# Patch tower with a routed expert layer: the orders of four engines laid anew, and two expert tiles begun inside the last quarter

## The chip, the cores and the metric

The kernel runs on one core of a Trainium2 chip, in fp32 throughout. The metric is the device time of one execution in microseconds (us); lower is better. Times "from the span's start" are positions in one profiled execution.

## The reference, cut to what matters

```python
# patches: 5 x 3 channels, 16 x 16 pixels, 128 images of 64 x 64 -> 2048 tokens of 128
h = layernorm(conv(concat([x, 4 shifted copies])) + b, 1e-3) * gamma + beta
h = h @ dense_w + dense_b
# attention inside each image: 16 tokens, 8 heads of 16
q, k, v = split(h @ w_qkv.T);  a = softmax(q k^T / 4) v
h = layernorm(h + a @ w_o.T)
# router: softmax over 4 groups and over 4 experts of each; the best two, the second
# only where the first two together stay under 0.9; tw = group weight * expert weight / 2
out = 0
for e in range(16):
    out += tw[:, e] * ((silu(h @ W1[e]) * (h @ W3[e])) @ W2[e])   # 128 -> 512 -> 128
h = layernorm(h + out)
```

The kernel sends each token only to the experts whose weight isn't zero (at most four).

## The kernel before, in words

**Front.** The 2048 tokens are worked in four quarters q = 0 to 3 of 512 tokens. For each quarter TensorE does the convolution (`conv(q, chunks)`, eight chunks of eight instructions, L1128), the transpose of the normalized patches (`norm_back`), keys, values and queries (L1198, L1201, L1206), the scores (`scores(q)`, L1227, 64 instructions), eight fills of transposed values (`value_fills`, L1239), the transpose of the exponentials (`probs_back`), the context (L1257, 64 instructions), its transpose (`context_back`), the attention output on top of the residual (`attention_out`, L1270), the transpose of the normalized rows (`x1_turned`), the router (L1285) and the counts of tokens per expert (`counts`, L1296, L1297). `keep_clock(n)` (L1163) is n products whose result nobody reads. VectorE has the statistics and the root (`patch_stats`, `attention_stats`, `scales`), the softmax, and the routing: `router_logits`, `router_ranks`, `router_select`, `router_weights` and `list_places`, which ends in `idx[q]` (L915), the place in the expert lists of each of the quarter's rows. ScalarE empties PSUM, applies the normalizations and the exponentials. Between ScalarE and TensorE lies a transfer: `blocks(q)` on the SyncE queue (L344) and, for q = 0 and 1, half of it on GpSimd (L460), spreads keys and values into block form. GpSimd then scatters the rows into lists in HBM, 16 indirect transfers a quarter (`scatter`, L476), strictly in order of q.

Every engine's order is written out by hand, at the end of its block: one list of calls each for TensorE, ScalarE and VectorE. An instruction waits on semaphores, and all that is behind it on its engine waits too. Quarters overlap only as far as these lists let them. In the kernel before one call, `scales(0, 2 * TPQ)`, takes the root of patches and attention together, and nothing of the experts begins before the last quarter's rows are normalized: `early_tiles` (the table of ten tiles known to be full after two quarters, `EARLY = 10`) comes after `attention_stats(3)`.

**Experts.** 40 tiles of 128 rows. For a tile, SyncE loads the rows and their weights from the lists (`load_tile`, L374 and L375), TensorE transposes them (`x_transpose`, L1406), VectorE copies them out (`put_xt`, L1009), `up` (L1416, 16 instructions) takes them to 1024 columns with weights that ScalarE has copied ahead (`bring_weights`, L686), ScalarE takes the SiLU (L681), VectorE multiplies (`gated`, L1013), `down` (L1423, 8 instructions) goes back to 128, VectorE scales (L1068) and GpSimd adds the rows into HBM sums (`add_results`, L500). The first eight steps are written out on SyncE, ScalarE and VectorE; the others run in a loop. Tile k + 2 is loaded once tile k has been transposed.

Tiles 0 to 9 need only the scatters of quarters 0 and 1. From tile 10 on, SyncE waits for all scatters, for `table_ok` and for 16 fillers behind the lists' ends (`fill_tail`): in steps u = 1 to 4 of the first eight SyncE issues two after each tile's loads (L386), and ScalarE one in each step u = 0 to 7 (L697). They need `tail_row_ok`, VectorE's last instruction of `list_places(3)`. SyncE loads tile 0 at `early_ok`. TensorE and ScalarE begin tile 0 once all expert weights are in (`w_in`; the last five are issued behind `blocks(3)`, L323). At the end the two sums are loaded, added, normalized and stored.

## Time and profile before

| | us |
|---|---|
| median of 3 runs (lowest to highest) | 312.9 (312.62 to 315.28) |
| the profiled execution's own time | 313.32 |
| its span | 311.6 |
| TensorE matmul busy in the span | 257.7 (83%) |
| VectorE, ScalarE, GpSimd busy | 147.1, 126.5, 155.5 |
| mean clock granted to TensorE | 0.91 of full |

The span is what the profile covers, 1.7 us less than the execution's own time. A busy TensorE here includes `keep_clock`, and matmuls at half clock, which take twice as long. PE is TensorE's matmul, PEld its weight load, DVE VectorE, ACT ScalarE, POOL GpSimd, SP SyncE; SPq and ACTq are their queues. The clock is given as a share of full speed: 1.00 is 2.4 GHz, 0.50 is 1.2 GHz.

### The profile page before, as it was taken

The numbers are of one execution on the slowest core, as the hardware profiler recorded it, in microseconds if no ns is written. First come the engines' busy times: TensorE is split into PE (matmuls) and PEld (weight loads), VectorE is DVE, ScalarE is ACT, GpSimd is POOL, SyncE is SP. The second block draws the span as 40 slices with busy tenths as digits, with TensorE's granted clock in tenths as the row PEclk, the third lists the DMA queues.
The fourth block names the chain that finished last, engine by engine and source line by source line (L and its number), as shares of the span: only waits on it lengthen the run. The fifth ranks groups of instructions, "written<-read, shape, count | busy, mean of one in ns | idle before, by whom it ended". The sixth has DMA issues, their size and how long they took to land.

```text
span 311.6 us, 7260 instructions
## 1 busy us (share of the span) xinstructions
PE 257.7 (83%) x2211; PEld 226.4 (73%) x2212; DVE 147.1 (47%) x552; ACT 126.5 (41%) x220; POOL 155.5 (50%) x182
## 2 busy tenths in 40 slices
PE   7588998997999697999878978899999999994000
PEld 7576786896779554876557968799999999994000
DVE  3212050063744365269995433345555555553085
ACT  1003247138124712640325545255665656650043
POOL 8400201530017731776777778786665666657030
PEclk9979999997799958797999999799999999998555
DMA  7989686850059705960133534355334433432813
GB/s 275 307 256 328 171 297 266 255 147 0 2 81 315 282 5 83 396 231 15 44 80 90 117 73 56 47 62 61 48 46 54 54 49 49 50 48 25 231 47 135
DMA packets 35134, 40.32 MB, mean 129 GB/s; under 512 B 10565, under 2 KB 29284, under 8 KB 34722
## 3 DMA queue, kind: packets, MB, share of 16 engines
q1 hardware_dynamic: 23728, 32.80, 34.4%
q0 software_dynamic: 8640, 5.63, 13.1%
q10 hardware_dynamic: 2738, 1.54, 1.8%
q8 instruction: 15, 0.25, 0.3%
q14 instruction: 13, 0.11, 0.1%
HBM read 27.99 MB, written 12.40 MB: 130 GB/s over the span
## 4 chain that ended last, share of the span: by engine, by line
PE 56%; DMA 16%; DVE 11%; ACT 7%; issue 3%; SPq 2%; ACTq 1%; POOL 1%; DVEq 0%; POOLq 0%
PE bank L1416 19%; PE bank L1423 8%; PE bank L1128 7%; DMA wqkv<-in_wqkv_t 6%; PE bank L1239 5%; DMA sums_odd<-kvblk,ids 4%; PE bank L1257 3%; ACT vblk L607 3%; DMA vblk<-lists 3%; PE bank L1227 2%; PE bank L1201 2%; PE bank L1153 2%; DMA wall<-sums_odd 2%; PE bank L1198 2%; PE bank L1406 1%
## 5 line engine op out<-in xcount | busy, mean ns | idle before, releaser
L476 POOL DMA_INDIRECT lists<-rows,idx x64 | 63.0, 985 | 55.6 <-DVE idx L915 37.1
L1416 PE MATMUL bank<-kvblk 128*128 128x128 f32 x640 | 79.9, 279 | 1.6 <-ACT kvblk L686 0.7
L1416 PEld LDWEIGHTS bank<-kvblk 128*128 128x128 f32 x640 | 76.0, 195 | 3.3 <-issue 2.4
L681 ACT ACTIVATE kvblk<-bank 128x512 f32<-128x512 f32 x40 | 23.9, 597 | 54.3 <-PE bank L1416 52.7
L686 ACT ACTIVATE kvblk<-wall 128x1024 f32 x40 | 42.2, 1057 | 6.8 <-issue 2.8
L1423 PE MATMUL bank<-wall,kvblk 128*128 x320 | 42.9, 277 | 0.7 <-DVE kvblk L1013 0.7
L1423 PEld LDWEIGHTS bank<-wall,kvblk 128*128 128x128 f32 x320 | 38.9, 192 | 1.3 <-issue 1.1
L500 POOL DMA_INDIRECT sums_even<-kvblk,ids x20 | 31.3, 1563 | 10.7 <-POOL waited L499 7.0
L500 POOL DMA_INDIRECT sums_odd<-kvblk,ids x20 | 31.5, 1573 | 8.8 <-issue 8.1
L1128 PE MATMUL bank<-wconv,wall 128*128 128x128 f32 (+2 forms) x256 | 32.5, 285 | 3.6 <-DMA wall<-in_xrim 3.6
L1128 PEld LDWEIGHTS bank<-wconv,wall 128*128 128x128 f32 (+2 forms) x256 | 31.3, 201 | 5.5 <-issue 5.5
L1013 DVE TENSOR_TENSOR kvblk<-kvblk,bank 128x512 f32<-128x512 f32 x40 | 27.5, 687 | 8.7 <-ACT kvblk L681 8.6
L1009 DVE COPY kvblk<-bank 128x128 f32<-128x128 f32 x40 | 11.7, 292 | 37.3 <-PE bank L1406 37.3
L607 ACT ACTIVATE vblk<-bank 128x512 f32<-128x512 f32 x32 | 19.1, 604 | 20.9 <-PE bank L1239 20.8
L1239 PEld LDWEIGHTS bank<-ident,kvblk 128*128 128x128 f32 x128 | 21.1, 248 | 6.7 <-ACT vblk L607 2.9
L1239 PE MATMUL bank<-ident,kvblk 128*128 128x128 f32 x128 | 23.9, 336 | 2.3 <-DMA kvblk<-kvT 1.6
L460 POOL DMA_DIRECT2D kvblk<-kvT x8 | 4.1, 524 | 40.3 <-issue 23.6
L769 DVE BATCH_NORM_STATS2 st6b<-bank 128x6 f32<-128x128 f32 x32 | 7.1, 285 | 32.5 <-PE bank L1128 31.6
L1068 DVE TENSOR_SCALAR kvblk<-bank,vblk 128x128 f32<-128x128 f32 x40 | 14.0, 351 | 6.1 <-DVE ids L1065 5.2
L499 POOL TENSOR_TENSOR waited<-mark 1x1 f32<-1x1 f32 x40 | 9.4, 235 | 13.8 <-DVE kvblk L1068 12.6
L1406 PE MATMUL bank<-ident,kvblk 128*128 128x128 f32 x40 | 11.1, 278 | 3.4 <-DMA vblk<-lists 3.4
L1163 PE MATMUL bank<-wqkv,ident 128*128 128x384 f32 x36 | 13.8, 527 | 0.0
(202 smaller groups left out, 308.1 us busy)
## 6 DMA issues: line engine op xcount, KB each, us to landing
wall<-in_wexp SPq DMA_DIRECT2D x16, 768.0 KB
wall<-in_xmain SPq DMA_DIRECT2D x3, 1536.0 KB, 6.7
kvblk<-lists SPq DMA_DIRECT2D x40, 64.0 KB
wall<-in_taps SPq DMA_DIRECT2D x2, 960.0 KB, 7.1
wall<-in_xmain SPq DMA_DIRECT2D x2, 768.0 KB, 9.0
wall<-in_xrim SPq DMA_DIRECT2D x4, 384.0 KB, 10.1
kvblk<-kvT SPq DMA_DIRECT2D x24, 64.0 KB
sums_odd<-filler SPq DMA_DIRECT2D x1, 1088.0 KB, 9.9
```

The costliest lines, as they stand in the source:

```text
L476: pool.indirect_dma_start(out=lists, out_offset=bass.IndirectOffsetOnAxis(ap=idx[:, q, n:n + 1].bitcast(U32), axis=0), in_=rows[:, q * TPQ ...
L500: pool.indirect_dma_start(out=sums[s], out_offset=bass.IndirectOffsetOnAxis(ap=ids[:, u:u + 1].bitcast(U32), axis=0), in_=yw[:, u, :], in_ ...
L607: ac.activation(vblk[:, 4 * f:4 * f + 4, :], VT[f % 2][:, :].rearrange("p (i d) -> p i d", d=D), ACT.Copy).then_inc(vt_act, 1)
L681: ac.activation(act[:, s, :], bank[2 * s][:, :], ACT.Silu).then_inc(act_ok, 1)
L686: ac.activation(wcur[:, s, :], wall[:, bass.ds(e * WEXP, 2 * HID)], ACT.Copy).then_inc(wc_ok, 1)
L1013: nc.vector.tensor_tensor(guT[:, s, :, :].rearrange("p c t -> p (c t)"), act[:, s, :], bank[2 * s + 1][:, :], ALU.mult).then_inc(gu_ok, 1)
L1068: nc.vector.tensor_scalar(yw[:, u, :], bank[5 + s][:, 0:D], meta[:, bass.ds((j * U + u) * META + e, 1)], float(G ** -0.5), ALU.mult, ALU.m ...
L1128: last = T.matmul(CONV[q][:, t * D:(t + 1) * D], xcol[0:k, s, ch, t * P:(t + 1) * P], wconv[0:k, ch, :], start=(ch == 0 and t == 0), stop= ...
L1239: last = T.transpose(VT[f % 2][:, (i % 4) * D:(i % 4 + 1) * D], kvblk[:, :, 0, i], ident[:, :])
L1406: T.transpose(bank[7][:, 0:P], xin[:, s, :], ident[:, :]).then_inc(xt_ps, 1)
L1416: last = T.matmul(bank[2 * s + c8 // HC][:, c8 % HC * P:(c8 % HC + 1) * P], wcur[:, s, c8 * P:(c8 + 1) * P], xT[:, s, :], start=True, stop ...
L1423: last = T.matmul(bank[5 + s][:, 0:D], guT[:, s, c4, :], wall[:, bass.ds(e * WEXP + 2 * HID + c4 * D, D)], start=(c4 == 0), stop=(c4 == HC ...
```

## The change

No arithmetic changes. The call lists of TensorE, ScalarE and VectorE are laid anew; the root is taken for patches and attention in calls of their own (`patch_scales`, `attention_scales`); `early_tiles` moves into quarter 2; tile 0 and tile 1 are transposed and taken up inside the last quarter; the table of the late tiles moves behind the first expert results. SyncE's load of tile 0 waits also for the last context. The waits that keep PSUM banks apart are set to fit. The number of `keep_clock` products goes from 18 to 20. The core of the diff (left out: the unchanged bodies of the late table, now `late_counts` and `late_table`, and waits that only name a bank):

```diff
             sp.wait_ge(early_ok, 1)
+            sp.wait_ge(ctx_ps, NQ)
             sp.wait_ge(scattered, 16 * K * TPQ * EARLY_QUARTERS)
             load_tile(0, 0, place_early)
...
 # ScalarE
             queries_out(0)
-            patch_normed(1)
-            ac.wait_ge(zeros, 5)
-
-            normed(1)
-            values(0, range(0, 1))
-            exp_scores(0)
...
+            ac.wait_ge(zeros, 5)
+
+            values(0, range(0, 2))
+            patch_normed(1)
+            exp_scores(0)
+            values(0, range(2, 5))
+            normed(1)
+            probs_out(0)
...
+            attention_normed(2)
+            exp_scores(3)
             x1_turned_out(2)
-            exp_scores(3)
+            values(3, range(2, 4))
             probs_out(3)
+            values(3, range(4, 5))
             exp_logits(2)
+            values(3, range(5, 8))
             context_turned_out(3)
-            x1_turned_out(NQ - 1)
-            exp_logits(NQ - 1)
-            ac.activation(warm[:, 0:1], ident[:, 0:1], ACT.Silu)
...
             bring_weights(0, 0, expert_early)
             bring_weights(1, 1, expert_early)
-
+            x1_turned_out(NQ - 1)
+            exp_logits(NQ - 1)
+            ac.activation(warm[:, 0:1], ident[:, 0:1], ACT.Silu)
             silu_of(0, 0)
 # VectorE
+            patch_scales(0)
+            patch_scales(1)
             shift_scores(0)
             sum_probs(0)
             normalize_context(0)
-            patch_stats(2)
-            attention_stats(0)
-            dve.wait_ge(yn_ok, 2)
-            scales(0, 2 * TPQ)
...
+            attention_scales(0)
+            shift_scores(1)
+            sum_probs(1)
+            patch_scales(2)
+            router_logits(0)
+            router_ranks(0)
+            router_select(0)
+            normalize_context(1)
+            router_weights(0)
+            list_places(0)
+            attention_scales(1)
+            patch_scales(3)
+            router_logits(1)
+            router_ranks(1)
+            shift_scores(2)
+            router_select(1)
+            sum_probs(2)
+            router_weights(1)
+            list_places(1)
             early_tiles()
-            router_logits(NQ - 1)
-            router_ranks(NQ - 1)
+            normalize_context(2)
             dve.wait_ge(trow_ps, 1)
...
             nc.vector.tensor_copy(tmp4[:, 2:3], tile_no[:, :]).then_inc(early_ok, 1)
...
+            attention_scales(2)
+            shift_scores(3)
+            sum_probs(3)
+            router_logits(2)
+            router_ranks(2)
+            router_select(2)
+            router_weights(2)
+            list_places(2)
+            normalize_context(3)
+            attention_stats(3)
+            put_xt(0, 0)
+            dve.wait_ge(x1_ok, 3)
+            scales(0, TPQ)
...
+            last.then_inc(x1_dve, 1)
+            put_xt(1, 1)
+            router_logits(3)
+            router_ranks(3)
+            router_select(3)
+            gated(0, 0)
+            router_weights(3)
+            list_places(3)
...
-            results(0, expert_early)
+            results(0, expert_early, steps_too=range(0, 1))
+            late_counts()
+            results(0, expert_early, steps_too=range(1, 2))
+            table_column(late_no[:, 0:1], ends[:, :], full[:, :], early[:, 0:1])
+            results(0, expert_early, steps_too=range(2, 4))
+            late_table()
+            results(0, expert_early, steps_too=range(4, U))
 # TensorE
             conv(1, range(3, CH))
-            conv(2, range(0, 4))
 
             scores(0)
-            norm_back(1)
-            value_fills(0, range(0, 1))
...
+            value_fills(0, range(0, 2))
+            conv(2, range(0, 1))
+            value_fills(0, range(2, 4))
+            conv(2, range(1, 2))
             residual(0)
             residual_bias()
-            conv(2, range(4, 5))
+            value_fills(0, range(4, 5))
+            norm_back(1)
+            probs_back(0)
...
+            table_rows(1)
             context_back(2)
+            keep_clock(2)
             attention_out(2)
-            value_fills(3, range(0, 6))
+            value_fills(3, range(0, 2))
 
             scores(3)
...
             counts(2)
+            context(3)
+            keep_clock(3)
             context_back(3)
+            keep_clock(1)
             attention_out(3)
-            keep_clock(6)
-            x1_turned(NQ - 1)
-            keep_clock(2)
-            router(NQ - 1)
-            table_rows(1)
-            keep_clock(4)
-            counts(NQ - 1)
-            keep_clock(4)
...
-            pe.wait_ge(early_ok, 1)
             pe.wait_ge(w_in, 16 * E)
-            keep_clock(1)
             x_transpose(0, 0, 32)
+            keep_clock(2)
             up(0, 0)
             x_transpose(1, 1, 32)
-            table_rows(2)
...
+            keep_clock(5)
+            x1_turned(NQ - 1)
+            keep_clock(2)
+            router(NQ - 1)
+            up(1, 1)
+            keep_clock(3, 6)
+            counts(NQ - 1)
+            keep_clock(2, 6)
+            x_transpose(2, 0, 64)
+            pe.wait_ge(yw_ok, 1)
+            down(0, 0, expert(0, expert_early))
```

In the new order of TensorE `scores(2)` stands behind all of `conv(3)`, `x1_turned(1)` and `router(1)`; the order from `scores(0)` to `attention_out(0)` has five chunks of `conv(2)`; from there to `router(1)` it has the other three and all eight of `conv(3)`.

## Rows read from the trace of the kernel before

**Rows 1.** The page, part 2: clock granted to TensorE in 40 slices of the span.

```profile
PEclk9979999997799958797999999799999999998555
```

**Rows 2.** Chain that ended last, in the expert loop: start us, us, what.

```profile
241.24 1.79 PE bank L1416 x16
...
244.02 1.79 PE bank L1416 x16
```

**Rows 3.** Timeline of TensorE: slow context(1), two fills, keep_clock(4), counts(3), tile 10.

```profile
73.99 0.80 PE L1153 MATMUL bank<-ident,rows 128*128 128x128 f32 x4 [2.08 <-ACT rows L565]
...
77.29 3.64 PE L1257 MATMUL bank<-vblk,ppair 128*32 128x128 f32 x64
...
102.36 1.44 PE L1239 MATMUL bank<-ident,kvblk 128*128 128x128 f32 x8
103.64 0.60 PE L1153 MATMUL bank<-ident,rows 128*128 128x128 f32 x4
...
153.11 2.85 PE L1163 MATMUL bank<-wqkv,ident 128*128 128x384 f32 x8
...
157.19 0.43 PE L1296 MATMUL bank<-sel,before 128*128 128x64 f32 x2 [1.23 <-DVE sel L869]
...
196.04 0.33 PE L1406 MATMUL bank<-ident,kvblk 128*128 128x128 f32 x1 [1.98 <-DMA vblk<-lists]
...
197.81 3.38 PE L1416 MATMUL bank<-kvblk 128*128 128x128 f32 x16
```

**Rows 4.** Timeline of SyncE: the loads of tiles 3 and 10.

```profile
165.16 0.33 SPq L374 DMA_DIRECT2D kvblk<-lists  x1
...
193.05 0.34 SPq L374 DMA_DIRECT2D kvblk<-lists  x1
```

**Rows 5.** Timeline of ScalarE: its last filler.

```profile
189.47 0.34 ACTq L697 DMA_DIRECT2D lists<-filler  x1
```

**Rows 6.** Timeline of GpSimd: the first of quarter 3's 16 scatters.

```profile
166.16 0.99 POOL L476 DMA_INDIRECT lists<-rows,idx  x1 [0.25 <-issue]
```

**Rows 7.** Line L476: durations in ns (min/median/max), and landing.

```profile
L476 POOL DMA_INDIRECT lists<-rows,idx x64: 977/979/1253, 92.4 to 185.4; - x64
...
DMA to landing us min/median/max: 2.2/2.4/3.3
```

**Rows 8.** Chain that ended last, first quarter on TensorE, at full clock.

```profile
31.53 1.71 PE bank L1201 x2
...
34.10 8.04 PE bank L1128 x72
42.14 1.88 PE bank L1227 x64
...
58.16 1.05 PE bank L1183 x2
```

**Rows 9.** SyncE's blocks(3), and its last transfer's landing in the chain.

```profile
117.71 4.95 SPq L344 DMA_DIRECT2D kvblk<-kvT  x8
```

```profile
122.07 2.32 DMA kvblk<-kvT
```

**Rows 10.** VectorE's timeline: places of quarter 1; root and softmax; routing of quarter 2.

```profile
122.12 0.17 DVE L915 TENSOR_SCALAR idx<-place 128x16 int32<-128x16 f32 x1
122.89 0.89 DVE L769 BATCH_NORM_STATS2 st6b<-bank 128x6 f32<-128x128 f32 x4 [0.59 <-PE bank L1270]
...
126.47 0.16 DVE L802 SCALAR_TENSOR_TENSOR shift<-mvb,rstdb 128x4 f32<-128x4 f32 x1
...
131.81 0.70 DVE L809 TENSOR_REDUCE smax<-bank 128x32 f32<-128x512 f32 x1 [5.17 <-PE bank L1227]
...
136.29 0.24 DVE L832 TENSOR_TENSOR lg<-bank,br 128x80 f32<-128x80 f32 x1 [0.44 <-PE bank L1285]
...
144.65 0.17 DVE L915 TENSOR_SCALAR idx<-place 128x16 int32<-128x16 f32 x1
```

**Rows 11.** Window while the last weights arrive (us; busy of PE, PEld, DVE, ACT, POOL; clock; DMA share; GB/s).

```profile
123.00:138.00 15.00, 12.97 (x178) 11.20 (x178) 7.19 (x31) 8.17 (x17) 11.56 (x12) 0.80 0.95 337
```

More of the change, by code:

```diff
@@ L999, in _, with patch_scales @@
[L999 to L1005 removed]
+            def patch_scales(q):
+                patch_stats(q)
+                if q:
+                    dve.wait_ge(yn_ok, q)
+                scales(TPQ, 2 * TPQ)
@@ L1034, in _ @@
-            table_column(late_no[:, 0:1], ends[:, :], full[:, :], early[:, 0:1])
+                                        bank[3 - 2 * s][:, :], ALU.mult).then_inc(gu_ok, 1)
+            patch_scales(0)
+            patch_scales(1)
+            shift_scores(0)
+            sum_probs(0)
+            normalize_context(0)
+            attention_scales(0)
[5 more added lines that the diff above has]
+            router_select(0)
@@ L1336, in _ @@
             residual(0)
             residual_bias()
-            conv(2, range(4, 5))
+            value_fills(0, range(4, 5))
+            norm_back(1)
+            probs_back(0)
+            value_fills(0, range(5, 7))
+            values(1)
+            value_fills(0, range(7, 8))
+            keys(1)
+            queries(1)
+            context(0)
+            conv(2, range(2, 3))
             context_back(0)
-            conv(2, range(5, 6))
+            conv(2, range(3, 5))
             attention_out(0)
-            conv(2, range(6, CH))
@@ L1351, in _ @@
+            context_back(1)
             norm_back(2)
-            conv(3, range(0, 1))
-            keys(2)
             conv(3, range(1, 2))
             values(2)
-            queries(2)
-            residual(1)
-            residual_bias()
-            counts(0)
-            context_back(1)
-            conv(3, range(2, 3))
-            attention_out(1)
-            conv(3, range(3, CH))
-            value_fills(2, range(0, 6))
-            scores(2)
-            value_fills(2, range(6, 8))
@@ L1368, in _ @@
-            x1_turned(1)
-            norm_back(3)
-            probs_back(2)
-            router(1)
-            keys(3)
-            context(2)
-            values(3)
-            queries(3)
+            attention_out(1)
+            conv(3, range(2, 4))
+            keys(2)
+            conv(3, range(4, CH))
+            x1_turned(1)
+            queries(2)
             residual(2)
             residual_bias()
-            counts(1)
+            router(1)
+            scores(2)
+            norm_back(3)
@@ L1379, in _ @@
+            value_fills(2, range(0, 2))
+            values(3)
+            keys(3)
+            queries(3)
+            value_fills(2, range(2, 4))
+            counts(1)
+            value_fills(2, range(4, 6))
+            probs_back(2)
+            value_fills(2, range(6, 8))
+            context(2)
+            table_rows(1)
             context_back(2)
+            keep_clock(2)
             attention_out(2)
-            value_fills(3, range(0, 6))
+            value_fills(3, range(0, 2))
@@ L1448, in steps @@
                     down(i, s, e_down)
[L1450 to L1451 removed]
+            steps(0, expert_early, steps_too=range(1, 3))
+            table_rows(2)
+            steps(0, expert_early, steps_too=range(3, U))
             pe.wait_ge(table_ok, 1)
```

210 lines of the change are left out of this document (99 added, 111 removed).

## Prediction

> **What bounds the kernel now.** I read the page first: TensorE is busy for 83% of the span, so its queue is the first suspect, but slices 10, 11, 15, 16, 17 and 19 of its clock row, all in the front, show 5 to 8 tenths of full speed, and slice 26 shows 7 [rows 1]. The chain of waits comes next. From tile 10 to the end it is TensorE alone, one `up` and one `down` every 244.02 - 241.24 = 2.78 us, 30 tiles, and then sums and normalization [rows 2]. None of this changes. So the end of the program moves with one event: the start of `up(10)`, at 197.81 now [rows 3].
>
> Read backwards from there: tile 10 was late by its transfer (1.98 us of idle before its transpose at 196.04), SyncE issued that load at 193.05, and the last filler before it had left ScalarE at 189.47 [rows 3 to 5]. SyncE begins the series of tiles with fillers at tile 3, at 165.16 [rows 4]. So from tile 3's load to `up(10)` there are 197.81 - 165.16 = 32.65 us of loads, fillers and steps. Tile 3's load comes 7.97 us behind `counts(3)` at 157.19 [rows 3, 4]. All in front of `counts(3)` is the front.
>
> In the front no engine is full. TensorE waits for ScalarE or VectorE (2.08 us ahead of the transposes at 73.99), then falls to half clock: the 64 instructions of `context(1)` take 3.64 us, where the scores, as many, took 1.88 at full clock [rows 3, 8]. The change touches just this.
>
> **Prices.** At full clock a chunk of `conv` is 8.04/9 = 0.89 us and eight instructions of the residual the same; `scores` 1.88 and `context` taken as the same; `values` 1.71; the residual's bias 1.05 [rows 8]. Two fills take 103.64 - 102.36 = 1.28, so one 0.64; a `keep_clock` 2.85/4 = 0.71 [rows 3]. Keys, queries, attention output and router have 512 columns or eight instructions each, and I take 0.9; a group of four transposes 0.5; counts 0.5 (all estimates from the rows next to them). On VectorE the root with its statistics is 126.63 - 122.89 = 3.75, `shift_scores` two passes of 0.70, so 1.4, `sum_probs` 1.1 (an estimate from that), and the routing from logits to places, with `normalize_context` in it, 144.82 - 136.29 = 8.5, of which the last 4.1 lie behind `router_select` (an estimate from the split of that stretch) [rows 10]. A scatter comes every (185.4 - 166.16)/15 = 1.283 and lands 2.4 later [rows 6, 7]. `blocks` takes SyncE 4.95 and lands 2.32 later [rows 9].
>
> **Part 1: quarter 0.** `conv(1)` ends at 34.10 + 5 x 0.89 = 38.6. Four chunks of `conv(2)` no longer stand ahead of `scores(0)`; the block transfers, not started earlier, allow it at some 39.2 (an estimate: SyncE and GpSimd begin them near 34.3, half of 4.95 plus 2.32). From there to the end of `attention_out(0)` TensorE's list holds: scores and context 3.8, eight fills 5.1, five chunks and the residual 5.3, bias 1.05, values 1.7, keys, queries, attention output 2.7, three groups of transposes 1.5. Sum 21.2, end 60.4. ScalarE's and VectorE's parts fit beside it, since a fill or a chunk stands behind each of their inputs.
>
> **Part 2: quarter 1.** To `router(1)` the list holds scores and context 3.8, eight fills 5.1, eleven chunks and two residuals 11.6, two biases 2.1, values 1.7, keys, queries, attention output and two routers 4.5, five groups of transposes 2.5, counts 0.5: 31.8, end 92.2. VectorE in this time: from 60.4 root 3.75, softmax 2.5 with 0.6 for the exponential, `patch_scales(2)` 3.75, routing of quarter 0 8.5: first places at 79.5. Splitting the root costs VectorE one more root per quarter, some 2.3 us twice; it is hidden as long as TensorE has chunks left, and it would cost that much where it has none.
>
> **Part 3: quarter 2.** Keys leave TensorE 7.8 us before 92.2; blocks(2) follows: 84.4 + 0.8 + 5.0 + 2.3 = 92.5, so TensorE waits 0.3. Scores, transposes, eight fills, values, keys, queries, counts and probabilities are 12.0: 104.5. `list_places(1)` is done near 103.6 (counts(1) at 101.5, and 2 us). The early table then costs nothing on TensorE's path, where it took VectorE 3 us of the last quarter. Context 1.9, normalization 0.8, transposes 0.5, two `keep_clock` 1.4, output 0.9 bring `attention_out(2)` to 111.0. blocks(3) may go when the last fill of quarter 2 is out, at 104.7, and lands at 112.0.
>
> **Part 4: the last quarter.** Two fills, scores: 115.2. Then VectorE's shift 1.4, exponential 0.6, and on TensorE six fills 3.8, two groups of transposes, router, residual, bias, counts 4.4, less what overlaps: `context(3)` runs from 124 to 126, held at its end by `router_select(2)`. VectorE does places of quarter 2 until 127 and only then normalizes; three and one `keep_clock` 2.85 with transposes and output end at 130.3. Before, places(2) stood ahead of the statistics in the same way.
>
> **Part 5: tile 0.** The new wait on the context costs 126 + 1 for SyncE's registers + 3.0 (193.05 to 196.04 [rows 3, 4]) = 130.0. The scatters of quarter 1 cost more: 103.6 + 0.9 + 16 x 1.283 = 125.0, landed 127.4, transposed at 131.5. Behind this `put_xt(0)` VectorE has the root, 2.4, and the rows' normalization, 1.4: 135.5. TensorE spends the time on two `keep_clock`, `up(0)` (1.79 [rows 2]) and five `keep_clock`: 131.6 + 1.4 + 1.8 + 3.6 = 138.4; so here `keep_clock` is late by 3 us. Transposes and copy 1.2, two `keep_clock` in it, router 2.3 in all: 141.4. VectorE's logits, ranks and select 3.8: 145.3. `up(1)` lies under it. `counts(3)` starts at 145.3, where it was 157.19. The weights: their last five took about 15 us from 123 to 138 at 0.95 of the transfers' capacity, behind blocks(3) issued until 122.7 [rows 9, 11]; now they start near 110 and are in at 126, before 131.5. Cover 5 us.
>
> **Part 6: to tile 10.** SyncE loads tile 3 once `tail_row` is written. Before, this was free (7.97 behind counts). Now it decides: `gated(0)` 0.7, weights and places 4.1, 0.2: 5.0 behind, at 150.3. `down(0)` waits for the same instruction (`yw_ok`), 3 us of idle. The fillers are as before, so `up(10)` = 150.3 + 32.65 = 183.0. The last scatter: quarter 2's end at 127 + 0.9 + 20.5 = 148.4, quarter 3's start at 151 and land at 174; the last filler leaves at 150.3 + 24.3 = 174.6 and lands later, so the fillers still decide. `up(10)` comes 14.8 us earlier. GpSimd's backlog of additions was gone long before the end and will be.
>
> **The sum.** 313.3 (the profiled execution) - 14.8 = 298.5 at full clock. Part 5 and 6 each have 1.2 to 3 us of idle, and in quarter 2 there are gaps near 1 us at 104 and 111. Before, an idle of 2.08 led to half clock, which doubled 1.9 of context [rows 3]. One such stretch where TensorE is on the path costs some 1.9 to 3.4; I add 1.5, about half of it: **300.0**. The profiled execution lies 0.4 above the median of the runs shown, less than the sum can tell.
>
> **A rule weighed.** Scatters ran beside a VectorE at work and took 977 to 1253 ns, median 979 [rows 7]; so VectorE does not hold them up here. The Trainium skill (SBUF — State Buffer, "Who interferes with whom") says the opposite of what the change needs: a VectorE instruction in a two-port mode, or one with two SBUF inputs beside a GpSimd one that reads SBUF, takes the pair of ports that it shares with GpSimd for its whole length, and the other is blocked until then. The change puts the first 32 scatters under VectorE's densest stretch. As a mechanism of this kernel, were each scatter to take the longest of these rows, 1.25 in place of 0.98, quarter 1's 16 would end 4.3 us later and tile 0, `counts(3)` and `up(10)` with them: 304.
>
> **Rivals.** (a) Half clock as often as before: three stretches on TensorE's path, of 2.5 us each on top of 298.5: 306. For it: six slices of the front below full clock now [rows 1]. Against: chunks, fills and `keep_clock` stand in the gaps. (b) Scatters held up by VectorE, 1.25 each: 304. Against it the median of 979 ns [rows 7]. (c) The gain stays in the front: `up(10)` is held by the scatters. It takes the last places, or the 64 scatters in line, to come no earlier: 166.16 to 185.4 is now set by quarter 2's scatters, not by places [rows 6, 7]. Were quarter 2's places to come at 143 again, time 312. Against: 16 us of room. (d) Slower: `put_xt(0)` stands ahead of the last root, so tile 0's load is now in the path of the last quarter. If places(1) come as late as now, 122.3 [rows 10], the scatters land at 146.1, tile 0 is transposed at 150.2, `counts(3)` follows 13.8 behind at 164, and `up(10)` 37.7 behind that, at 201.7: 317. It decides from tile 0 at 146.3 on, that is places(1) at 118.4, 15 us behind my sum. Against: TensorE's own list up to there is 65 us long and would need 15 of idle.
>
> **How the numbers follow.** Forecast 0.60, its own range 296 to 303. (a) 0.18, (b) 0.05, (c) 0.07, (d) 0.07; 0.03 is left for less than 296. The range for 8 in 10 takes in (a), (b) and the bounds: 293 (no `keep_clock` on the path, part 5's 3 us back, and keys to counts at the rows' shortest) to 307. About 1% is what a measurement of this kernel can tell from no change. Faster by over that: 0.86; within: 0.07; slower: 0.07.
>
> **What would show it.** In the profile after: attention_out(0) ending near 60, first places near 79.5, places(1) near 104, tile 0's transpose near 131, `counts(3)` near 145, SyncE's tile 3 some 5 us behind it, and 32 to 33 us from there to `up(10)`. If `up(10)` minus tile 3's load is not 32 to 33, part 6 is wrong; if `counts(3)` is later than 150, the lists have waits that my sums miss; if tile 0 is held by weights, part 5 is wrong.

## The result

The changed kernel takes 299.8 us (median of 5, 294.33 to 300.85), the kernel before 312.9 (5 runs, 312.62 to 316.34): ratio 0.943, interval 0.9325 to 0.9539. All ratios and intervals here and below go by the fast runs alone (those within 1.5% of the fastest of the same kernel, of the change's five 294.33 and 297.72), while the medians take in every run, which is why 0.943 is below 299.8/312.9 = 0.958. The forecast was 300.0. The profiled execution is the fastest of the five, 294.33 us with a span of 292.6, and that of the kernel before, with 313.32, is close to its median: the profiles below account for a gain of 19.0 us, the medians differ by 13.1, and the difference is the spread between executions of the change. In this profile `up(10)` starts at 180.78, 17.0 us earlier than in [rows 3], where 14.8 had been forecast.

First the profile's clock row, which answers to [rows 1]. Of the six slices of the front that the forecast named (10, 11, 15, 16, 17 and 19) none is below full clock any more; slice 3 is at 7 in both kernels, and a new stretch stands at slices 21 and 22.

```profile
PEclk9979999999999999999968999999999999999555
```

Then windows of the two kernels between `attention_out(0)` and `attention_out(2)`, and from there to `counts(3)` (columns as in [rows 11]). Before:

```profile
60.00:122.00 62.00, 55.87 (x524) 44.92 (x523) 29.96 (x131) 26.44 (x55) 18.82 (x18) 0.89 0.43 124
122.00:158.00 36.00, 30.87 (x255) 22.66 (x254) 25.79 (x124) 12.69 (x24) 25.58 (x26) 0.86 0.47 160
```

After:

```profile
59.00:109.00 50.00, 48.35 (x523) 40.01 (x522) 37.17 (x174) 24.94 (x54) 24.19 (x24) 1.00 0.57 170
109.00:144.00 35.00, 32.60 (x292) 25.15 (x291) 22.90 (x100) 14.17 (x26) 24.40 (x25) 1.00 0.51 166
```

The first line of each is nearly the whole result. TensorE issues the same count of instructions (524 and 523) in 50 us in place of 62. Of these 12 us, 55.87 - 48.35 = 7.5 are busy time, nearly all of it clock: 0.89 before, 1.00 after. The other 4.5 are idle time, 6.1 before and 1.7 after. VectorE's work in the stretch grows from 30.0 to 37.2, since routing and the early table have moved into it. The second lines differ by 1 us only.

TensorE's timeline of the change, at the places that answer to [rows 3]:

```profile
38.53 1.95 PE L1265 MATMUL bank<-kvblk,qpair 128*32 128x128 f32 x64 [0.56 <-DMA kvblk<-kvT]
...
58.65 1.06 PE L1308 MATMUL bank<-wo,ctxT 128*128 128x128 f32 x8
...
108.64 1.05 PE L1308 MATMUL bank<-wo,ctxT 128*128 128x128 f32 x8
...
128.08 1.16 PE L1308 MATMUL bank<-wo,ctxT 128*128 128x128 f32 x8
130.18 0.30 PE L1452 MATMUL bank<-ident,kvblk 128*128 128x128 f32 x1 [0.94 <-DMA vblk<-lists]
...
133.51 3.39 PE L1194 MATMUL bank<-wqkv,ident 128*128 128x384 f32 x10
136.74 0.60 PE L1184 MATMUL bank<-ident,rows 128*128 128x128 f32 x4
...
143.40 0.43 PE L1337 MATMUL bank<-sel,before 128*128 128x64 f32 x2 [0.15 <-DVE sel L875]
...
149.10 2.07 PE L1469 MATMUL bank<-wall,kvblk 128*128 x8 [3.60 <-DVE yseed L1074]
150.96 3.62 PE L1462 MATMUL bank<-kvblk 128*128 128x128 f32 x16
...
178.97 0.33 PE L1452 MATMUL bank<-ident,kvblk 128*128 128x128 f32 x1 [0.92 <-DMA vblk<-lists]
...
180.78 2.02 PE L1462 MATMUL bank<-kvblk 128*128 128x128 f32 x16 [0.33 <-issue]
```

and SyncE's loads of tiles 3 and 10, with ScalarE's last filler between them [rows 4, 5]:

```profile
148.80 0.33 SPq L374 DMA_DIRECT2D kvblk<-lists  x1
...
176.69 0.34 SPq L374 DMA_DIRECT2D kvblk<-lists  x1
```

```profile
172.79 0.34 ACTq L703 DMA_DIRECT2D lists<-filler  x1
```

In the kernel before, the four calls of `attention_out` start at 61.47, 90.67, 121.41 and 142.17. So `up(10)` moved by 61.47 - 58.65 = 2.8 up to `attention_out(0)`, by 9.95 from there to `attention_out(2)` (59.94 before, 49.99 after), by 1.0 from there to `counts(3)`, and by 3.2 behind it: 37.38 us from `counts(3)` to `up(10)`, 40.62 before. The sum is 17.0.

The one stretch of half clock left between `scores(0)` and the end of the expert loop follows the 3.60 us of idle ahead of `down(0)`: that `down` takes 2.07 and the next `up` 3.62, where the later ones take 1.06 and 1.95.

### The profile page after: what moved, and what is told of

Read it like the earlier page. It is cut to its first block, busy times and chain, and to the rows that moved or that the text cites. A ratio compares the mean times of both kernels' runs of the same rounds, so it can differ in the third digit from the quotient of the medians.

```text
span 292.6 us, 7287 instructions
## 1 busy us (share of the span) xinstructions
PE 246.5 (84%) x2215; PEld 220.5 (75%) x2216; DVE 149.3 (51%) x574; ACT 124.6 (43%) x220; POOL 155.4 (53%) x182
## 4 chain that ended last, share of the span: by engine, by line
PE 55%; DMA 17%; SPq 7%; DVE 7%; issue 6%; POOL 4%; ACT 2%; ACTq 1%; DVEq 0%; POOLq 0%
PE bank L1462 20%; PE bank L1469 10%; DMA wqkv<-in_wqkv_t 6%; PE bank L1159 4%; PE bank L1277 4%; POOL lists L477 4%; DMA vblk<-lists 3%; DMA wall<-sums_odd 3%; PE bank L1237 2%; SPq L344 2%; PE bank L1194 2%; PE bank L1265 2%; DMA kvblk<-kvT 2%; PE bank L1184 2%; PE bank L1452 1%
## 5 line engine op out<-in xcount | busy, mean ns | idle before, releaser
L1469 PE MATMUL bank<-wall,kvblk 128*128 x320 | 43.8, 281 | 4.3 <-DVE yseed L1074 3.6
L1469 PEld LDWEIGHTS bank<-wall,kvblk 128*128 128x128 f32 x320 | 40.0, 197 | 5.2 <-issue 5.1
L501 POOL DMA_INDIRECT sums_odd<-kvblk,ids x20 | 31.5, 1574 | 8.6 <-issue 6.7
L1277 PEld LDWEIGHTS bank<-ident,kvblk 128*128 128x128 f32 x128 | 20.4, 254 | 4.3 <-issue 3.2
L1277 PE MATMUL bank<-ident,kvblk 128*128 128x128 f32 x128 | 22.4, 315 | 0.3 <-DMA kvblk<-kvT 0.3
L1194 PE MATMUL bank<-wqkv,ident 128*128 128x384 f32 x40 | 14.4, 490 | 0.0
L1452 PE MATMUL bank<-ident,kvblk 128*128 128x128 f32 x40 | 11.2, 280 | 3.0 <-DMA vblk<-lists 3.0
(202 smaller groups left out, 297.9 us busy)
```

Of the source, the lines that this page charges most:

```text
L501: pool.indirect_dma_start(out=sums[s], out_offset=bass.IndirectOffsetOnAxis(ap=ids[:, u:u + 1].bitcast(U32), axis=0), in_=yw[:, u, :], in_ ...
L1194: T.matmul(bank[b][:, 0:3 * D], ident[:, :], wqkv[:, :], start=True, stop=True)
L1277: last = T.transpose(VT[f % 2][:, (i % 4) * D:(i % 4 + 1) * D], kvblk[:, :, 0, i], ident[:, :])
L1452: T.transpose(bank[7][:, 0:P], xin[:, s, :], ident[:, :]).then_inc(xt_ps, 1)
L1469: last = T.matmul(bank[5 + s][:, 0:D], guT[:, s, c4, :], wall[:, bass.ds(e * WEXP + 2 * HID + c4 * D, D)], start=(c4 == 0), stop=(c4 == HC ...
```

## The experiments

Each kernel is the changed one with one edit, unless it says otherwise. Ratios are to the kernel before, measured beside it. The kernels came in three sets: the first four on one chip, the next four and the last four on another. The first and the last set have the unchanged change in them; the second has none, so its kernels can be held against the change only by their ratios, and the change itself has 0.943, 0.945 and 0.955 in its three measurements.

**The change again.**

> The changed kernel unchanged, beside the others on one chip. Its five runs spanned 294.3 to 300.9 us, its granted clock 0.927 to 0.950; the profiled one had a single stretch at half clock, 148.4 to 155.0. Clock theory: the longer runs have one or two more such stretches, so time and mean clock go together, some 3 us for each 0.01 to 0.02. Rival: the time varies by transfers, at the same clock. Expected 294 to 301, ratio 0.94 to 0.96.

Measured: 296.49 us (6 runs, 294.49 to 299.53), ratio 0.945 (0.9396 to 0.9503). In this set mean clock and time don't go together: 0.935 with 294.53 us, 0.945 with 297.97. So the clock is not all that spreads the runs. It isn't free of blame either: in the first measurement the three slowest runs (299.8 to 300.85 us) are those with the lowest clocks, 0.927 to 0.931, against 0.946 and 0.950 in the other two. In this profile `counts(3)` is at 144.73, tile 3's load at 150.20 and `up(10)` at 181.36. It also has a stretch of half clock in the front that the first profile of the change doesn't have, in `scores(2)`, which took 1.95 us there:

```profile
90.95 3.57 PE L1265 MATMUL bank<-kvblk,qpair 128*32 128x128 f32 x64
```

`counts(3)` stands 86.4 us behind `attention_out(0)` here, 84.8 in the first profile.

**The rings alone: nothing of the experts inside the last quarter.** The early table and both tiles go back behind the last normalization, as in the kernel before; the new orders of the quarters stay.

```diff
 # VectorE
-            early_tiles()
             normalize_context(2)
...
             attention_stats(3)
-            put_xt(0, 0)
...
-            put_xt(1, 1)
+            early_tiles()
             router_logits(3)
...
 # TensorE
+            keep_clock(4)
             counts(NQ - 1)
+            keep_clock(4)
+            pe.wait_ge(early_ok, 1)
+            pe.wait_ge(w_in, 16 * E)
+            keep_clock(1)
+            x_transpose(0, 0, 32)
+            up(0, 0)
```

> New orders for the quarters, but the table of early tiles and tiles 0 and 1 stand where they were: after the last normalization and after counts(3). SyncE theory (up(10) follows tile 3's load by 32 us, and that load follows tail_row or tile 1's transpose): no tile 0 in front of the last root, early table 3.2 back on the path, so counts(3) near 142 to 143 as in the changed kernel, tile 0 transposed near 145, tile 3 loaded near 149 to 150, up(10) near 181 to 182: 295 to 298, within 1% of the changed kernel. Rival (the two tiles begun inside the last ring are the gain): 5 us or more behind the changed kernel, 301 to 304.

Measured: 296.79 us (295.25 to 298.41), ratio 0.946 (0.9415 to 0.9508): the same as the change. Its TensorE in the profile, tile 0, `up(0)`, the first two `down` with the `up` between them, and tile 10:

```profile
145.80 0.27 PE L1443 MATMUL bank<-ident,kvblk 128*128 128x128 f32 x1
...
146.46 2.05 PE L1453 MATMUL bank<-kvblk 128*128 128x128 f32 x16 [0.38 <-DVE kvblk L978]
...
152.53 1.06 PE L1460 MATMUL bank<-wall,kvblk 128*128 x8
153.42 1.95 PE L1453 MATMUL bank<-kvblk 128*128 128x128 f32 x16
...
180.04 0.33 PE L1443 MATMUL bank<-ident,kvblk 128*128 128x128 f32 x1 [1.98 <-DMA vblk<-lists]
```

Its `attention_out(0)` is at 59.38, 0.7 us later than in the change, and measured from there tile 0 is transposed 14.9 us later and `down(0)` 2.7 us later (93.15 against 90.45 behind). Yet tile 10 is transposed only 0.3 us later (120.66 against 120.32), since it waits for something else: ScalarE's last filler leaves at 173.43 here and at 172.79 there, and SyncE's load of tile 10 follows at 177.19 and 176.69. The rings (the new orders of the quarters) bring the gain; of the two tiles begun early almost nothing reaches `up(10)`. Which part of the new orders does it, TensorE's list, ScalarE's, VectorE's or the root taken in two calls, was not taken apart, but for the four chunks of `conv(2)` below.

**The two tiles alone: old ring orders.** The kernel before, with the new end of the last quarter and the early table in quarter 2.

```diff
 # the kernel before, VectorE
                 attention_stats(q)
+                if q == NQ - 1:
+                    put_xt(0, 0)
...
+                if q == 2:
+                    early_tiles()
...
 # TensorE, behind attention_out(3): the new end, as in the change
+            x_transpose(0, 0, 32)
+            keep_clock(2)
+            up(0, 0)
+            x_transpose(1, 1, 32)
```

> The old orders of the quarters with the new end: early table after quarter 2's root, tiles 0 and 1 begun inside the last quarter. My rival (d) of the prediction: with places(1) at 122 as before, the scatters land at 146, tile 0 is transposed at 149 to 150 and holds back the last root; counts(3) near 162 to 163, up(10) near 200: 315 to 317, slower than before by 0.5 to 1.3%. Tiles theory: two tiles of 2.8 us and 3.6 us of table come off: 305 to 308.

Measured: 316.07 us (12 runs, 312.28 to 323.95), ratio 1.005 (1.0007 to 1.0097): about half a percent slower than before. This is the mechanism of rival (d). Its profile shows places of quarter 1 on VectorE, then tile 0's transpose and `counts(3)` on TensorE:

```profile
121.52 0.17 DVE L916 TENSOR_SCALAR idx<-place 128x16 int32<-128x16 f32 x1
```

```profile
147.80 0.44 PE L1411 MATMUL bank<-ident,kvblk 128*128 128x128 f32 x1 [4.04 <-DMA vblk<-lists]
...
162.41 0.43 PE L1309 MATMUL bank<-sel,before 128*128 128x64 f32 x2
```

With places as late as in [rows 10], TensorE stands idle for 4.04 us until tile 0's rows are there, and the last root is queued behind `put_xt(0)`. `counts(3)` is 5.2 us later than before (157.19). Half of that is given back at once: tile 3's load stands only 5.4 us behind it, at 167.80, where it stood 7.97 behind [rows 3, 4], so it is 2.6 us later than before; the profiled execution, 315.74 us, takes 2.4 more.

**Both `up` behind `counts(3)`.** The `keep_clock` products take their places ahead of it.

```diff
             x_transpose(0, 0, 32)
-            keep_clock(2)
-            up(0, 0)
+            keep_clock(5)
+            pe.wait_ge(xt_ok, 1)
             x_transpose(1, 1, 32)
...
-            up(1, 1)
-            keep_clock(3, 6)
+            keep_clock(5, 6)
             counts(NQ - 1)
-            keep_clock(2, 6)
+            up(0, 0)
+            up(1, 1)
```

> The changed kernel with tiles 0 and 1 loaded and transposed where they are, but both up products behind counts(3), keep_clock in their places, and the first gated product behind tail_row. SyncE theory: they fit in the 3.6 us in which TensorE waits for tail_row, and gated(0) leaves the path of the places (0.7 us): tile 3's load and up(10) 0 to 1 us earlier, and TensorE not idle there, so no half clock at 149: 0 to 2 us faster than the changed kernel. Tiles theory: 3.6 us slower.

Measured: 296.67 us (294.61 to 299.93), ratio 0.9445 (0.9395 to 0.9495). No loss. `up(0)` runs at 152.96, `up(1)` at 156.15, and `up(10)` 32.7 us behind tile 3's load, where the change has 32.0. It says the same as the rings alone.

**Three `keep_clock` fewer.**

```diff
             x_transpose(1, 1, 32)
-            keep_clock(5)
+            keep_clock(2)
             x1_turned(NQ - 1)
```

> The changed kernel with two keep_clock in place of five ahead of x1_turned(3). Path theory: VectorE has quarter 3's rows at 134.6, TensorE turns them at 136.7 only because of keep_clock; with three fewer (2.1 us) it follows the rows, counts(3) and tile 3's load come 2 us earlier: 2 us faster than the changed kernel, 293 to 295 in the median. Rival (they pay for themselves by the clock): TensorE idles near 133 to 135, falls to half clock over router and up(1): no gain or 1 to 2 us slower.

Measured: 297.25 us (296.03 to 300.94), ratio 0.9474 (0.944 to 0.9508). In the profile `counts(3)` comes 83.0 us behind `attention_out(0)`, where the first profile of the change has 84.8: 1.8 us sooner (the three profiles of the change have 84.8, 86.4 and 84.5). But between tile 3's load and `up(10)` there are 35.0 us in place of 32.0, with half clock at 150 to 153 and 170 to 174. What was expected to be 2 us faster can't be told from the change.

**The seed of `yw` set early.** The instruction for which `down(0)` waited 3.60 us.

```diff
             put_xt(1, 1)
+            for n in range(2):
+                nc.vector.memset(yseed[:, n:n + 1], 0.0).then_inc(yw_ok, 1)
             router_logits(3)
```

> The changed kernel with the two memsets that free down(0) ahead of router_logits(3) in place of behind tail_row. TensorE no longer waits 3.6 us ahead of down(0), which then runs near 145.5; but put_xt(2), ahead of up(2), stands behind tail_row still. SyncE theory: tile 3's load stays 5.4 behind counts(3) and up(10) 31 to 33 behind that: the same time within 1 us. Rival (TensorE's idle of 3.6 us and the half clock that follows it are on the path): 3 to 5 us faster.

Measured: 298.8 us (295.75 to 302.26), ratio 0.9503 (0.9455 to 0.9552). The idle ahead of `down(0)` is gone, and 1.91 us of it come back one step later, where `up(2)` waits for `put_xt(2)`, which is queued on VectorE behind `list_places(3)`. This profile has two stretches of half clock in quarter 3, between 119.9 and 131 us, ahead of anything that was edited, and `counts(3)` comes 87.5 us behind `attention_out(0)`; so only what follows `counts(3)` is to be compared. From there to `up(10)` it takes 37.5 us, against 37.4, 36.6 and 36.9 in the three profiles of the change. No gain: this idle is not on the path as long as tile 3's load and the fillers are.

**SyncE's wait behind its load.** The wait for `tail_row` only in the steps in which SyncE issues fillers, so that tile 3's load doesn't stand behind it.

```diff
-                    if tails_too:
+                    if tails_too and SP_TAILS[u]:
                         sp.wait_ge(tail_row_ok, 1)
```

> The changed kernel with SyncE's wait for tail_row only in the steps that issue fillers, so that tile 3 is loaded ahead of it, near 137. SyncE theory: its series of loads and fillers from tile 4 on starts with the fillers at 148.1 in place of 150.5, so all loads from tile 4 to 10 come 2 to 2.5 us earlier, as long as ScalarE's last filler, which goes with TensorE's steps, comes too: 2 us faster than the changed kernel (median 294 to 295). Rival (TensorE or the scatters hold the steps): no difference; the last scatter lands near 171.5 and allows tile 10 from 172 on, so it does not hold.

Measured: 296.55 us (292.37 to 300.8), ratio 0.9403 (0.9344 to 0.9461). `up(10)` comes 35.8 us behind `counts(3)`, 0.9 to 1.6 less than in the three profiles of the change. Tile 10 now waits 1.79 us for its rows, behind a filler that leaves ScalarE at 174.08. The time alone doesn't settle it.

**ScalarE's fillers early.**

```diff
-ACT_TAILS = (1, 1, 1, 1, 1, 1, 1, 1)
+ACT_TAILS = (2, 2, 2, 2, 0, 0, 0, 0)
```

> The changed kernel with ScalarE's eight fillers two at a time in its first four steps, none in steps 4 to 7. Filler theory: tile 10 is loaded at 176.7 since the last filler left at 172.8; without it the load follows the transpose of tile 8 (174.0) or the last scatter's landing (171.5), so up(10) comes 2 to 2.5 us earlier, and the 1 to 2 us of idle ahead of it go: 2 us faster than the changed kernel. Rival: ScalarE's first steps get 0.7 us longer each and the tiles 1 to 4 later by as much, no gain.

Measured: 296.25 us (292.5 to 299.41), ratio 0.9449 (0.94 to 0.9498). `up(10)` comes 34.8 us behind `counts(3)`, 1.8 to 2.6 less than in the three profiles of the change, SyncE loads tile 10 at 172.18 in place of 176.69, and there is no idle ahead of its transpose any more. So the last filler did hold tile 10. The median moves by less than its spread.

**The change a third time, as yardstick of the last set.**

> The changed kernel once more, nothing edited, as the yardstick for the three others of this set on the same chip. If the spread of 294 to 300 us comes from when the inputs arrive, its profile shows attention_out(0) between 58 and 62, and counts(3) minus attention_out(0) is 84.5 +- 1 again, whatever the time is; if the spread comes from the clock, that difference varies by the length of the half-clock stretches instead.

Measured: 298.2 us (296.53 to 300.1), ratio 0.955 (0.9507 to 0.9592). The profile has `counts(3)` 84.5 us behind `attention_out(0)`, as expected for inputs that come late; the second profile, with 86.4, has shown that the distance isn't the same whatever the time. Its first scores:

```profile
40.35 1.95 PE L1265 MATMUL bank<-kvblk,qpair 128*32 128x128 f32 x64 [0.78 <-DMA kvblk<-kvT]
```

They are 1.8 us later than in the first profile of the change, and the execution took 296.53 in place of 294.33, 2.2 more. Where the 1.8 us arise can be read ahead of them. The first profile of the change, then this one, each with its window from 24 to 26 us (columns as in [rows 11]):

```profile
22.84 0.88 PE L1172 MATMUL bank<-wqkv,x1T 128*128 128x384 f32 x2 [1.58 <-DMA wqkv<-in_wqkv_t]
...
26.02 0.73 PE L1178 MATMUL bank<-bf,wqkv 128*128 128x1 f32 x6
```

```profile
24.00:26.00 2.00, 2.00 (x20) 2.00 (x19) 0.80 (x5) 0.87 (x4) 0.00 (x0) 1.00 1.00 412
```

```profile
22.81 0.95 PE L1172 MATMUL bank<-wqkv,x1T 128*128 128x384 f32 x2 [2.84 <-DMA wqkv<-in_wqkv_t]
...
27.61 0.73 PE L1178 MATMUL bank<-bf,wqkv 128*128 128x1 f32 x6
```

```profile
24.00:26.00 2.00, 2.00 (x11) 2.00 (x11) 0.00 (x0) 0.87 (x4) 0.00 (x0) 0.50 0.96 307
```

The weights are there at the same time. TensorE had run out of work earlier and waited longer for them, 2.84 us in place of 1.58, and what follows runs at half clock: 1.6 of the 1.8 us are clock, not input.

**Three edits together**: the early seed, the wait behind the load and ScalarE's early fillers.

> Three edits together: the seed's memsets ahead of the last router logits, SyncE's wait for tail_row only where it issues fillers, ScalarE's eight fillers at the first four steps. Theory (after counts(3) three things in turn hold tile 10: tile 3's load, the idle ahead of down(0), the last filler; taking one away shows the next): together up(10) starts 31.5 to 33 us behind counts(3), where it was 37.4 in the profile of the change and 35.8 and 34.8 with one edit; the last scatter of the last quarter, landed 24 to 25 us behind counts(3) plus SyncE's 4 us, is the next thing to hold it. Time 4 to 5 us under again2, ratio to it near 0.985. Rival (the time behind counts(3) is TensorE's own list, and the profiled differences were chance): up(10) 34 to 35 behind counts(3), time within 1.5 us of again2.

Measured: 294.33 us (291.75 to 295.64), ratio 0.9418 (0.9376 to 0.946). That is 3.9 us under the change of the same set, and the two intervals don't touch. Against the change's ratio in the first set, 0.945 (0.9396 to 0.9503), they do: that this version is faster than the change is likely, that it is so by 3.9 us is not shown. In the profiles `up(10)` comes 118.8 us behind `attention_out(0)`, against 121.4 to 123.0 in the three of the change, and 34.2 us behind `counts(3)`, less than with any one edit, though not the 31.5 to 33 expected: 34 to 35 was the figure of the rival, by which TensorE's own list sets this distance, while the time is that of the theory. Its TensorE shows how both can be:

```profile
142.83 0.43 PE L1337 MATMUL bank<-sel,before 128*128 128x64 f32 x2 [0.15 <-DVE sel L875]
...
144.78 1.06 PE L1469 MATMUL bank<-wall,kvblk 128*128 x8
147.74 2.79 PE L1462 MATMUL bank<-kvblk 128*128 128x128 f32 x16 [1.90 <-DVE kvblk L979]
150.32 0.42 PE L1452 MATMUL bank<-ident,kvblk 128*128 128x128 f32 x1
151.31 2.07 PE L1469 MATMUL bank<-wall,kvblk 128*128 x8 [0.57 <-DVE kvblk L983]
154.03 3.78 PE L1462 MATMUL bank<-kvblk 128*128 128x128 f32 x16 [0.64 <-DVE kvblk L979]
...
176.06 0.27 PE L1452 MATMUL bank<-ident,kvblk 128*128 128x128 f32 x1
...
177.06 1.95 PE L1462 MATMUL bank<-kvblk 128*128 128x128 f32 x16
```

Tile 10 is no longer waited for: its transpose at 176.06 has no idle ahead of it. TensorE itself is what `up(10)` now waits for. It stands idle for 1.90 us until `put_xt(2)`, queued behind the places, is done, and then works some 10 us at half clock, in which these two `up` and one `down` take 2.79 + 3.78 + 2.07 - 1.95 - 1.95 - 1.06 = 3.7 us more than at full clock.

**The four chunks ahead of `scores(0)` again.**

```diff
             conv(1, range(3, CH))
+            conv(2, range(0, 4))
 
             scores(0)
             value_fills(0, range(0, 2))
-            conv(2, range(0, 1))
             value_fills(0, range(2, 4))
-            conv(2, range(1, 2))
             residual(0)
...
             context(0)
-            conv(2, range(2, 3))
             context_back(0)
-            conv(2, range(3, 5))
+            conv(2, range(4, 5))
```

> The four chunks of conv(2) stand ahead of scores(0) again, everything else as in the change. They are 3.6 us of TensorE that must be done anyway, so what is lost is only the cover they gave to ScalarE's copies and VectorE's root. Part 1 of the prediction: scores(0) starts 3 us later (41.5), attention_out(0) 2 to 3.5 us later, and counts(3) by as much: time 2 to 3.5 us over again2. Rival (the order within quarter 0 does not matter, since VectorE's chain of roots sets the first quarters): attention_out(0) later by under 1 us and the time within 1 us of again2.

Measured: 300.39 us (297.73 to 302.99), ratio 0.96 (0.9549 to 0.965), 2.2 us over the yardstick with intervals that overlap. `scores(0)` starts at 40.70 without a wait, `attention_out(0)` at 59.27: 0.6 later than in the first profile of the change, 0.9 later than in the second, and 1.2 earlier than in the yardstick, which lost 1.6 us to half clock ahead of its `scores(0)`. In the profiles the order of quarter 0 is thus worth 1 us or less, as the rival had it; the time leans to the theory. It stays open between 0 and 3 us.

**No `keep_clock` at all.** Twenty products left out.

```diff
             context_back(2)
-            keep_clock(2)
             attention_out(2)
...
             context(3)
-            keep_clock(3)
             context_back(3)
-            keep_clock(1)
             attention_out(3)
...
             x_transpose(0, 0, 32)
-            keep_clock(2)
             up(0, 0)
             x_transpose(1, 1, 32)
-            keep_clock(5)
             x1_turned(NQ - 1)
-            keep_clock(2)
             router(NQ - 1)
             up(1, 1)
-            keep_clock(3, 6)
             counts(NQ - 1)
-            keep_clock(2, 6)
```

> All keep_clock matmuls of the change are left out: two behind context_back(2), four around context_back(3), nine around the first two tiles and the last router, five around counts(3). Theory of the prediction (they hold the clock, and stand on TensorE's path for at most 3 us): several slices of the clock row between 110 and 145 us fall to half, and each stretch costs 1.9 to 3.4 us where TensorE is on the path: counts(3) 2 to 5 us later behind attention_out(2), less up to 3 us for the filler work itself, time 0 to 4 us over again2. Rival (they are pure load on the path): counts(3) 3 us earlier, time 2 to 3 us under again2.

Measured: 295.01 us (293.31 to 298.49), ratio 0.9443 (0.9402 to 0.9484), 3.2 under the yardstick; the intervals don't touch. The clock does fall, in two stretches; the change has 1.00 in the first, and in the second until 148:

```profile
128.00:136.00 8.00, 6.03 (x30) 5.23 (x28) 5.21 (x26) 2.15 (x3) 6.17 (x7) 0.57 0.30 83
142.00:153.00 11.00, 6.02 (x32) 5.80 (x31) 6.89 (x33) 1.95 (x3) 8.62 (x10) 0.53 0.26 63
```

and `up(0)` takes 3.78 us in place of 1.95. Even so `counts(3)` comes 82.4 us behind `attention_out(0)` in place of 84.8, that is 2.3 sooner (84.5 and 86.4 in the other two profiles of the change). The clock that these products hold up is worth no more here than the time they stand in the way. Up to `up(10)` only part of this is left in the profile (120.97 us behind `attention_out(0)`, 121.4 to 123.0 in the three of the change). In the first set the change had the ratio 0.945, as this kernel has here. So that the products cost 3 us, as the medians of this one set say, is not shown; but no run shows a gain from them.

## Why the prediction was right, and where it missed

**The whole as one event.** That the end moves with `up(10)` held. From `up(10)` to the end of the span are 111.8 us, 113.8 before. The forecast had no term for these 2 us. Most of them are clock: at `up(10)` itself the kernel before ran at half clock, 3.38 us [rows 3], where the change takes 2.02, and over the 20 us from there its granted clock was 0.93, against 1.00 in the change.

**Parts 1 to 4.** TensorE's anchors came 0.7 to 2.0 us before their forecasts: `attention_out(0)` ended at 59.7 (forecast 60.4), `router(1)` at 91.2 (92.2), `scores(2)` started at 91.3 (92.5), places(1) were there at 102.1 (103.6), `attention_out(2)` ended at 109.7 (111.0), `scores(3)` at 113.2 (115.2), `attention_out(3)` at 129.2 (130.3). First places on VectorE: 79.5, as forecast. At `attention_out(2)` the forecast contradicts its own terms: 104.5 + 1.9 + 0.8 + 0.5 + 1.4 + 0.9 are 110.0, not 111.0, and 110.0 would have been the closer figure. Adding up TensorE's list at the prices of full clock gave each quarter to about 1 us because TensorE really is the bound there: busy for 48.35 of 50 us. The gain is in quarters 1 and 2, where TensorE waits less for its inputs and runs at full clock; what either would bring without the other, no run separates.

**Part 5.** Tile 0 was transposed at 130.2 (131.5), held by its transfer, the critical chain's `DMA vblk<-lists`, and not by weights; `counts(3)` was at 143.4 (145.3). "Here `keep_clock` is late by 3 us" has the right sign: without three products `counts(3)` came 1.8 us sooner, without any 2.3. What the forecast did not see is that the two tiles inside the last quarter, whose path it worked out in detail, bring no time that these runs can tell: without them the kernel has the ratio 0.946, with them 0.945.

**Part 6.** Tile 3's load stood 5.40 us behind `counts(3)` (forecast 5.0), `down(0)` idled 3.60 (3), and `up(10)` came 31.98 behind the load (32.65). That the fillers decide, and not the scatters, was right: the last one left ScalarE at 172.79 (174.6). ScalarE's early fillers confirm it, and the three edits together show what comes behind: TensorE, with the scatters close by (the last one starts at 167.52 there, and tile 10's load at 171.46).

**The size.** The profile's own sum, 313.3 - 17.0, gives 296.3; less the 2 us behind `up(10)` it is 294.3, the profiled execution. The 5.7 us between it and the forecast are three terms: the front, 2.2 us shorter at `up(10)` than the sum, these 2.0, and the 1.5 added for half clock. The last was to be one stretch: it came, behind the idle of `down(0)`, and cost 2.07 - 1.06 + 3.62 - 1.95 = 2.7 us of TensorE. How much of this reached `up(10)` is not shown; TensorE waited again for rows later, 1.14 us at 165.12 and 0.92 ahead of tile 10, so not all of it did. The stretch lies between `counts(3)` and `up(10)`, a distance that the forecast had already 0.3 us too long without it. So the 1.5 us stood for something that is measured inside another term. That the median of 299.8 fell on 300.0 is luck to this extent: the 17 runs of the change in three sets have a median of 297.9 and lie between 294.3 and 300.9.

**The spread.** The forecast had none. In the profiles of the changed kernel and its variants with the same quarter 0, `scores(0)` starts between 38.1 and 41.9 us, and `attention_out(0)` follows 20.1 us behind it. Two things move `scores(0)`. One is half clock behind the wait for the first weights: 1.6 us in the third profile of the change. The other is the transfer itself: in the profile with SyncE's wait behind its load, where `scores(0)` comes last, at 41.92, these weights are used from 24.62 on, 1.8 us later than in the first profile of the change, and half clock follows as well. A stretch of half clock behind `attention_out(0)` comes on top of this, in the second profile of the change and in that of the early seed. So the granted clock has a large part in what the profiles show of the spread. How much of the whole spread it makes, and what decides whether it falls, was not tried.

**The rivals.** (a) Half clock as often as before: it did not come. In the first profile the clock is 1.00 from 59 to 144; the second has one stretch there, which costs 1.6 us, and not three of 2.5. (b) Scatters held up by VectorE: refuted for these scatters by their line, whose columns are as in [rows 7].

```profile
L477 POOL DMA_INDIRECT lists<-rows,idx x64: 978/982/1025, 80.4 to 168.1; - x64
```

The longest takes 1025 ns, where before it was 1253, although VectorE is now busy for 15.40 of the 20.60 us in which the first 16 run (10.21 of 21.10 before). The mechanism that the Trainium skill describes (SBUF — State Buffer, "Who interferes with whom"), by which VectorE and GpSimd block each other at the shared pair of ports, does not show in these transfers: the median moved by 3 ns. How many of VectorE's instructions beside them are of the kinds that take the pair, this line doesn't tell, and whether it touches other work of GpSimd, no run here shows. (c) The gain stays in the front: it did not, all 16.4 us by which tile 3's load came earlier reached `up(10)`. For the early tiles something like it holds, though the fillers and not the scatters are what holds them: of the 2.7 us that they gave `down(0)`, 0.3 reached tile 10. (d) is shown as a mechanism by the two tiles alone, 316 us where 317 had been worked out, with `up(10)` at 200.75 (forecast 201.7). The change escapes it only because places(1) come at 102 in place of 122.

## What to carry over

When two inputs of an in-order engine come at different times, order its list so that work already possible stands in front of each late input; here 523 instructions of TensorE took 50 us in place of 62, 7.5 of the difference in busy time, nearly all of it clock. Starting later work early pays only where that work, or what it enables, is what the next stage waits for: find the last wait ahead of the steady loop (here a filler on ScalarE's queue) before moving anything else, and expect the next one behind it. Products that only hold the clock are to be priced as work on the path, and taken out once to see. Where runs of one kernel spread by 2%, put the unchanged kernel beside every set of edits, and profile it more than once before a difference of 1 to 2 us in one profile is laid to an edit.

## What was not expected of the hardware

Half clock set in behind idles of 3.60 us (ahead of `down(0)`), of 1.90 (in the version with three edits, for 10 us) and of 2.06 (ahead of `counts(3)` without `keep_clock`), while the steps from 156 to 181 us of the change, with idles of 1.14, 0.85 and 0.92 us among them, ran at 1.00. Nor did it take an idle at all. In the second profile of the change TensorE was busy without a gap from 60 to 90 us at 1.00, as it was in the first (columns as in [rows 11]),

```profile
60.00:90.00 30.00, 30.00 (x312) 25.27 (x310) 22.43 (x113) 14.39 (x32) 10.84 (x10) 1.00 0.38 96
```

and yet the clock fell near 91 us, within `scores(2)`, to 0.50 for some 3 us, while in the first profile the same instructions ran on at 1.00. The idles ahead of a fall are thus not the whole cause, and no run here shows what else decides. `scores(0)` starts at times 3.9 us apart in profiled executions of kernels in which no instruction ahead of it differs, in part by the same cause, and a front in a fixed order hands this on to its end.
